# A graph network's last layer: wider products in the walk that merges edges into nodes

## The chip, the cores and the metric

The kernel runs on one core of a Trainium2 chip. The metric is the device time of one execution in microseconds, smaller is better. TensorE multiplies matrices, VectorE (DVE) and ScalarE (ACT) do elementwise work, GpSimd (POOL) issues gathers from device memory, SyncE (SP) issues plain transfers. All run side by side and wait for each other by semaphores.

## The reference

100,000 nodes with 32 features go through four residual graph layers; each sums something over the edges that end at a node. There are 50,000 edges, sorted by their end node `dst`. The last layer, on which the change works:

```python
loops = jnp.arange(n); src_all, dst_all = concat([src, loops]), concat([dst, loops])
deg = segment_sum(ones, dst_all, n)
h = (feature * rsqrt(deg)) @ W.T
agg = segment_sum(h[src_all], dst_all, n)
x = x + relu(agg * rsqrt(deg) + bias)
```

All values are f32.

## The kernel before

Edges stand in 49 chunks of 1024 (`NC`), each 8 tiles of 128 edges: 392 edge tiles. Nodes stand in 784 columns of 128, 16 to a chunk (`NODE_COLS`). Up to layer 3 the layers run one after the other; each has a loop over the 49 chunks in which GpSimd gathers 8 x 128 rows a chunk (L403), into a ring of four slots, and the other engines compute.

Layer 3 (`layer3`) has two overlapping works. In the chunk work TensorE turns the gathered rows (L448), VectorE scans them along the sorted edges (L466, L482, with a carry by TensorE, L476 and L477), TensorE turns the sums back and adds the edges' own rows (L2289, L2290), and VectorE scales them, adds the bias and leaves the new value of each edge's end node in `state` (L2366 to L2369). After 49 chunks `state` has a 128x32 tile for each of the 392 edge tiles.

The second work puts these values at the nodes: the *merge walk*. Edge tiles and node columns are both in the order of nodes, so a walk of 392 + 784 - 1 = 1175 steps meets every pair of an edge tile and a node column that can share nodes. A step is one f32 product, a 128x128 one-hot matrix (which edge ends at which node of the column) times the 128x32 `state` tile, whose number is read from a list into a register (`load_list`, L2217). Steps are taken in blocks of `STEP` = 16, one PSUM bank a block, step n of a block writing columns n, n+16, n+32, ... (L2299). For each block

- VectorE compares to make the 16 one-hot matrices (L2310), a ring of three, made two blocks ahead, and copies the block's 16 flags 32 times over (L2316);
- when TensorE has done the block, VectorE adds what the block before carried into the first step (L2326) and scans the bank along the steps of one edge tile (L2329) into one of 28 slots of `acc`;
- ScalarE copies the last step of each node column from `acc` into `picks`, 16 small copies a chunk of nodes from positions in a register list (L2267), and VectorE puts these over the nodes' base values where a node has edges (L2337, "choice"); SP stores the result and loads the next base, three buffers in turn.

The order is written out by hand. `step_turns` gives the turn of each block: the one after the chunk that holds the block's last edge tile. In a turn each engine does the chunk's work, then the block. Behind the last chunk only blocks are left, one a turn: 74 blocks in all, of which blocks 23 to 73 are issued behind the last chunk's work. The lists of the walk (which edge tile a step has, where a node column's last step stands in `acc`) are counted by VectorE in layer 2 (`dve_count`, `dve_plan`), a count a turn, and stored by SP.

Of the kernel before, what the change touches and what calls it, by code (L numbers as in the profile page):

```python
# [34 lines left out]
STEP = 16  # L35
ACCS = 28
HOTS = 3
# [151 lines left out]
def build(nc, d, NC):  # L189
# [4 lines left out]
    with ExitStack() as ctx:  # L194
# [31 lines left out]
        k.dst_rows = sb("dst_rows", [P, NC, Q])  # L226
        k.dst_index = sb("dst_index", [P, NC * Q], U32)
# [15 lines left out]
        k.state = sb("state", [P, NC, Q * F])  # L243
# [64 lines left out]
        k.hot_ready = signal("hot_ready")  # L308
        k.merged = signal("merged")
# [25 lines left out]
        with ExitStack() as first:  # L335
            def early(name, shape, dt=F32):
                return first.enter_context(nc.sbuf_tensor(name, shape, dt))

            k.line_same = early("line_same", [k.SP, LINE + 1])
            k.line_far = early("line_far", [k.SP, LINE + 1])  # L340
            k.line_fwd = early("line_fwd", [k.SP, k.SP])
            k.line_bwd = early("line_bwd", [k.SP, k.SP])
            k.line_far_fwd = early("line_far_fwd", [k.SP, k.SP])
            k.line_far_bwd = early("line_far_bwd", [k.SP, k.SP])
            k.line_ones = early("line_ones", [k.SP, k.SP])
            k.carry_col = early("carry_col", [k.SP, 1])
# [5 lines left out]
            k.alpha = early("alpha", [P, NC, 2 * Q])  # L352
            k.src_index = early("src_index", [P, NC * Q], U32)
# [12 lines left out]
            layer1_sums(k)  # L366
# [1365 lines left out]
class StepPlan:  # L1732


    def __init__(self, k, sb):
        self.low, self.count, self.start = sb("low", [P, k.TE]), sb("count", [P, k.TE], F16), sb("start", [P, k.TE])
        self.reached = sb("reached", [P, k.TE])
        self.number = sb("number", [P, k.PLANS])
        self.tiles, self.lasts = sb("tiles", [P, k.PLANS]), sb("lasts", [P, k.PICKS])
        self.rows = sb("rows_of_steps", [P, 3, k.PLANS], I32)  # L1740
        self.past = sb("past", [P, 2, k.PICKS])
        self.slots = sb("slots", [P, 3, k.PICKS], I32)


def dve_count(dve, order, plan, starts, at, out):


    order.settle(dve.tensor_scalar(plan.reached[:], starts[:], plan.number[:, at:at + 1], None, ALU.is_le))
    order.settle(dve.tensor_reduce(out, plan.reached[:], AX, ALU.add))


def dve_plan(dve, k, order, plan):


    ring = float(ACCS * STEP)
# [11 lines left out]
    order.settle(dve.tensor_scalar(plan.lasts[:], plan.lasts[:], 1.0, 0.0, ALU.subtract, ALU.max))  # L1767
    order.settle(dve.tensor_tensor(plan.lasts[:], plan.lasts[:], plan.number[:, 0:k.PICKS], ALU.add))
    turns = -(-k.STEPS // (ACCS * STEP))
    order.settle(dve.tensor_scalar(plan.past[:, 0, :], plan.lasts[:], ring, None, ALU.is_ge))  # L1770
    for n in range(2, turns + 1):
        order.settle(dve.tensor_scalar(plan.past[:, 1, :], plan.lasts[:], n * ring, None, ALU.is_ge))
        order.settle(dve.tensor_tensor(plan.past[:, 0, :], plan.past[:, 0, :], plan.past[:, 1, :], ALU.add))
    order.settle(dve.scalar_tensor_tensor(plan.lasts[:], plan.past[:, 0, :], -ring, plan.lasts[:], ALU.mult, ALU.add))
    order.settle(dve.tensor_copy(plan.slots[:, 0, :], plan.lasts[:]))
    order.note(dve.tensor_scalar(plan.slots[:, 1, :], plan.slots[:, 0, :], 4, 9, ALU.arith_shift_right, ALU.logical_shift_left))
    order.settle(dve.tensor_scalar(plan.slots[:, 2, :], plan.slots[:, 0, :], STEP - 1, None, ALU.bitwise_and))
    dve.tensor_tensor(plan.slots[:, 0, :], plan.slots[:, 1, :], plan.slots[:, 2, :], ALU.bitwise_or).then_inc(k.planned.sem, 1)


def layer2_first(k):
# [3 lines left out]
    with ExitStack() as ctx:  # L1785
# [20 lines left out]
        with nc.Block() as block:  # L1806
# [101 lines left out]
            def _(dve):  # L1908
# [4 lines left out]
                for turn in skewed(NC, LATEST, LEAD):  # L1913
# [20 lines left out]
                    if turn.at == 3:  # L1934
                        dve.wait_ge(*k.plan_loaded.at(3))
                        order.settle(dve.tensor_tensor(plan.start[:], plan.low[:], plan.count[:], ALU.add))
                    if 4 <= turn.at < 4 + k.PLANS:
                        dve_count(dve, order, plan, plan.start, turn.at - 4, plan.tiles[:, turn.at - 4:turn.at - 3])
                    if 4 + k.PLANS <= turn.at < PLANNED:
                        at = turn.at - 4 - k.PLANS  # L1940
                        dve_count(dve, order, plan, plan.low, at, plan.lasts[:, at:at + 1])
# [5 lines left out]
            def _(sp):  # L1947
# [20 lines left out]
                for turn in skewed(NC, LATEST, LEAD):  # L1968
# [23 lines left out]
                    if turn.at == PLANNED + 1:  # L1992
                        sp.wait_ge(*k.planned.at(1))
                        with nc.allow_non_contiguous_dma("a step's number lies on a partition"):
                            for table, data in ((k.step_edge, plan.tiles[:]), (k.step_rows, plan.rows[:, 0, :]),
                                              (k.node_slots, plan.slots[:, 0, :])):
# [224 lines left out]
def layer3(k):  # L2221
# [5 lines left out]
    with ExitStack() as ctx:  # L2227
# [10 lines left out]
        keep = sb("keep", [P, k.BLOCKS * STEP], BF16)  # L2238
# [7 lines left out]
        flags = k.step_ends[:].rearrange("p g n -> p (g n)").bitcast(BF16)[:, 0:HOTS * LINE].rearrange("p (b n) -> p b n", n=LINE)  # L2246
# [3 lines left out]
        with nc.Block() as block:  # L2250
# [8 lines left out]
            def _(act):  # L2259
                act.wait_ge(*k.lists_loaded.at(4))  # L2260
                for c in range(NC):
                    if c >= RING:
                        act.wait_ge(*k.chosen.at(c - RING + 1))
                    act.wait_ge(*k.steps_summed.at(node_block(k, c) + 1))
                    at = load_list(act, f"slot{c}", slots[c:c + 1, :], ACCS * LINE - LINE + STEP - 1)
                    for n in range(NODE_COLS):
                        last = act.activation(picks[:, c % RING, n, :], acc_all[:, bass.ds(at[n], F, STEP)], ACT.Copy)  # L2267
                    last.then_inc(k.picked.sem, 1)

            @block.tensor  # L2270
            def _(pe):
                state = k.state[:].rearrange("p c (q f) -> p (c q) f", f=F)
# [6 lines left out]
                for turn in range(turns[-1] + 1):  # L2279
# [12 lines left out]
                    for b in [b for b, at in enumerate(turns) if at == turn]:  # L2292
# [4 lines left out]
                        at = load_list(pe, f"row{b}", rows[b:b + 1, :], k.TE - 1)  # L2297
# [6 lines left out]
            def _(dve):  # L2304
                order = k.dve

                def one_hot(b):
# [6 lines left out]
                    if b >= HOTS:  # L2314
                        dve.wait_ge(*k.steps_summed.at(b - HOTS + 1))
                    order.note(dve.tensor_copy(flags[:, b % HOTS, :].rearrange("p (f s) -> p f s", s=STEP),  # L2316
                                               keep[:, b * STEP:(b + 1) * STEP].unsqueeze(1).to_broadcast([P, F, STEP])))

                def sum_steps(b):

                    first = steps[b % BANKS][:, 0::STEP]
                    dve.wait_ge(*k.merged.at(b + 1))
                    if b:
                        dve.wait_ge(*k.steps_summed.at(b))
                        before = acc[:, (b - 1) % ACCS, STEP - 1::STEP]
                        order.settle(dve.scalar_tensor_tensor(first, before, keep_first[:, b:b + 1], first, ALU.mult, ALU.add))  # L2326
                    if b >= ACCS:
                        dve.wait_ge(*k.picked.at(b - ACCS + 1))
                    dve.tensor_tensor_scan(acc[:, b % ACCS, :], flags[:, b % HOTS, :], steps[b % BANKS][:], 0.0, ALU.mult, ALU.add  # L2329
                                           ).then_inc(k.steps_summed.sem, 1)  # L2330

                def choose(c):
# [13 lines left out]
                order.note(dve.memset(keep[:, 0:1], 0.0))  # L2346
                order.settle(dve.tensor_tensor(keep[:, 1:], step_edge[:, 1:k.BLOCKS * STEP], step_edge[:, 0:k.BLOCKS * STEP - 1],
                                               ALU.subtract))
                first = keep[:].rearrange("p (b s) -> p b s", s=STEP)[:, :, 0]
                order.settle(dve.tensor_copy(keep_first[:], first))  # L2350
                order.note(dve.memset(first, 0.0))
# [6 lines left out]
                for b in range(HOTS - 1):  # L2358
                    one_hot(b)
                chosen = 0  # L2360
                for turn in range(turns[-1] + 1):
# [134 lines left out]
```

## Time and profile before

| | |
|---|---|
| median of 3 runs | 3848.07 us (3843.2 to 3850.02) |
| profiled execution | 3851.47 us, span 3849.3 us |
| busy over the span | TensorE 68%, weight loads 54%, VectorE 64%, ScalarE 24%, GpSimd 66% |
| chain, by line (of the span) | GpSimd gathers of layer 3 10.5%, walk's products 9.0%, issue 3.2% |

The page gives the busy share of each engine in 40 slices of the span, the granted clock of TensorE (1.00 is 2.4 GHz, 0.50 is 1.2 GHz), and the chain of work that ended last. PE stands for TensorE's matmul passes and PEld for its weight loads, which overlap them. An f32 product is recorded as two passes, each with a weight load of its own. Times of single rows are microseconds from the start of the span.

### The profile page before, as it was taken

The numbers are of one execution on the slowest core, as the hardware profiler recorded it, in microseconds if no ns is written. First come the engines' busy times: TensorE is split into PE (matmuls) and PEld (weight loads), VectorE is DVE, ScalarE is ACT, GpSimd is POOL, SyncE is SP. The second block draws the span as 40 slices with busy tenths as digits, with TensorE's granted clock in tenths as the row PEclk, the third lists the DMA queues.
The fourth block names the chain that finished last, engine by engine and source line by source line (L and its number), as shares of the span: only waits on it lengthen the run. The fifth ranks groups of instructions, "written<-read, shape, count | busy, mean of one in ns | idle before, by whom it ended". The sixth has DMA issues, their size and how long they took to land. (4 is left out here: it accounts for less than half of the span.)

```text
span 3849.3 us, 40088 instructions
## 1 busy us (share of the span) xinstructions
PE 2633.3 (68%) x11970; PEld 2064.1 (54%) x11970; DVE 2479.0 (64%) x5470; ACT 933.0 (24%) x2827; POOL 2555.5 (66%) x2563
## 2 busy tenths in 40 slices
PE   1992006666668898747689899676675666668999
PEld 0220004444446777536566566455554565658999
DVE  4997827777766666589834333688886444445665
ACT  0001213333322322212233333233332000001333
POOL 5777777777767777448777777777776777771000
PEclk9996555555568878665699999655655555555555
DMA  5103525454422222123254654333332111111222
GB/s 107 21 14 85 161 70 131 125 135 128 127 55 63 63 63 68 47 53 81 69 154 147 125 151 146 102 104 102 102 103 72 25 25 25 25 25 35 78 77 77
DMA packets 259326, 324.08 MB, mean 84 GB/s; under 512 B 61669, under 2 KB 145128, under 8 KB 259088
## 3 DMA queue, kind: packets, MB, share of 16 engines
q1 hardware_dynamic: 183526, 281.75, 23.8%
q0 software_dynamic: 75584, 39.74, 8.2%
q8 instruction: 100, 1.64, 0.2%
q14 instruction: 116, 0.95, 0.1%
HBM read 179.15 MB, written 142.52 MB: 84 GB/s over the span
## 5 line engine op out<-in xcount | busy, mean ns | idle before, releaser
L403 POOL DMA_INDIRECT dest_ring<-x,dst_index x392 | 409.0, 1043 | 155.6 <-issue 118.9
L2299 PEld LDWEIGHTS bank<-state,l_hot 128*128 128x128 f32 x2368 | 508.0, 333 | 0.0
L2299 PE MATMUL bank<-state,l_hot 128*128 x2368 | 506.3, 400 | 0.0
L403 POOL DMA_INDIRECT l_ring<-table,table_index x392 | 408.1, 1041 | 136.8 <-issue 119.2
L403 POOL DMA_INDIRECT l1a_ring<-table,table_index x392 | 392.9, 1002 | 135.1 <-issue 119.2
L403 POOL DMA_INDIRECT l2b_ring<-table2b,table_index x392 | 386.4, 986 | 124.5 <-issue 119.3
L403 POOL DMA_INDIRECT l_ring<-table,src_index x392 | 381.2, 972 | 126.1 <-issue 119.2
L403 POOL DMA_INDIRECT l2a_ring<-table,table_index x392 | 373.8, 953 | 122.5 <-issue 119.2
L2267 ACT ACTIVATE l_picks<-l_acc 128x32 f32 x784 | 120.3, 246 | 771.1 <-issue 565.7
L1168 PE MATMUL bank<-ident,l_n_rows 128*128 128x128 f32 x196 | 53.6, 429 | 261.7 <-ACT l_n_rows L1136 261.7
L1168 PEld LDWEIGHTS bank<-ident,l_n_rows 128*128 128x128 f32 x196 | 44.0, 261 | 262.9 <-ACT l_n_rows L1136 262.9
L2310 DVE TENSOR_TENSOR l_hot<-l_count,l_targets 128x2048 f32<-128x2048 f32 x74 | 168.6, 2279 | 0.1
L987 DVE TENSOR_SCALAR dest_hot_lo<-dest_iota_lo,dest_lo 128x784 bf16<-128x784 f16 x392 | 168.2, 429 | 0.0
L448 PE MATMUL bank<-ident,l_rows 128*128 128x128 f32 x98 | 33.8, 449 | 178.9 <-ACT l_rows L1125 178.9
L2326 DVE SCALAR_TENSOR_TENSOR bank<-l_acc,l_keep_first,bank 128x32 f32<-128x32 f32 x73 | 19.9, 273 | 189.0 <-PE bank L2299 189.0
L1039 PE MATMUL bank<-dest_hot_lo,dest_hot_hi 128*128 128x392 bf16 x392 | 134.2, 342 | 5.0
L1040 PE MATMUL bank<-dest_hot_lo,dest_hot_hi 128*128 128x392 bf16 x392 | 130.2, 332 | 0.0
L1383 PE MATMUL bank<-attn_parts,l1a_hidden 128*128 128x4 f32 x784 | 118.7, 283 | 16.3 <-ACT l1a_hidden L1361 16.1
L1383 PEld LDWEIGHTS bank<-attn_parts,l1a_hidden 128*128 128x128 f32 x784 | 115.8, 234 | 25.9 <-ACT l1a_hidden L1361 25.6
L1039 PEld LDWEIGHTS bank<-dest_hot_lo,dest_hot_hi 128*128 128x128 bf16 x392 | 37.7, 96 | 154.0 <-DVE dest_hot_lo L987 153.4
L448 PEld LDWEIGHTS bank<-ident,l_rows 128*128 128x128 f32 x98 | 14.2, 204 | 193.4 <-ACT l_rows L1125 193.4
L482 DVE TENSOR_TENSOR_SCAN l_sums<-same,bank 128x256 f32<-128x256 bf16 x98 | 73.6, 751 | 67.0 <-PE bank L477 67.0
(404 smaller groups left out, 6950.1 us busy)
## 6 DMA issues: line engine op xcount, KB each, us to landing
table<-dest_table SPq DMA_DIRECT2D x49, 264.0 KB
l_n_h<-table SPq DMA_DIRECT2D x49, 264.0 KB
dest_xin<-x SPq DMA_DIRECT2D x49, 256.0 KB, 3.0
l_n_x<-x SPq DMA_DIRECT2D x49, 256.0 KB, 4.1
nodes_after<-l_n_x SPq DMA_DIRECT2D x49, 256.0 KB, 3.3
table<-l_n_out SPq DMA_DIRECT2D x49, 256.0 KB
l1a_attr<-edge_attr SPq DMA_DIRECT2D x49, 256.0 KB
edge_gaps<-l1a_gap SPq DMA_DIRECT2D x49, 256.0 KB
```

Of the source, the lines that this page charges most:

```text
L403: pool.indirect_dma_start(out=ring[:, slot, q, :], out_offset=None, in_=table, in_offset=bass.IndirectOffsetOnAxis(ap=index[:, n * Q + q:n ...
L448: last = pe.transpose(columns[:, h * P:(h + 1) * P], rows[:, h * P:(h + 1) * P], k.ident[:])
L482: dve.tensor_tensor_scan(sums, flat(k.same[:, bass.ds(c, 1), 0:SPAN]), columns, carry, ALU.mult, ALU.add).then_inc(k.scanned.sem, 1)
L987: dve.tensor_scalar(hot_lo[:, q, :], iota_lo[:], lo[:, at], None, ALU.is_equal).then_inc(k.onehot.sem, 1)
L1039: pe.matmul(counts[0], hot_hi[:, q, :], hot_lo[:, q, 0:half], start=False, stop=False)
L1040: pe.matmul(counts[1], hot_hi[:, q, :], hot_lo[:, q, half:JN], start=False, stop=False).then_inc(k.counted.sem, 1)
L1168: last = pe.transpose(n_columns[:, part * P:(part + 1) * P], n_rows[:].rearrange("p n f -> p (n f)")[:, part * P:(part + 1) * P], k.ident[:])
L1383: last = pe.matmul(logit[:, h * Q + j * 4:h * Q + j * 4 + 4], hidden[:, m.place, part, j * SPAN + h * P:j * SPAN + (h + 1) * P], k.attn_pa ...
L2267: last = act.activation(picks[:, c % RING, n, :], acc_all[:, bass.ds(at[n], F, STEP)], ACT.Copy)
L2299: last = pe.matmul(steps[b % BANKS][:, n::STEP], hot[:, b % HOTS, n, :], flat(state[:, bass.ds(at[n], 1), :]), start=True, stop=True)
L2310: dve.tensor_tensor(hot[:, b % HOTS, :, :], count[:].unsqueeze(1).to_broadcast([P, STEP, P]), spread(targets[:, b * STEP:(b + 1) * STEP], ...
L2326: order.settle(dve.scalar_tensor_tensor(first, before, keep_first[:, b:b + 1], first, ALU.mult, ALU.add))
```

## The change

- A block has 14 steps, in a bank of 16 columns a feature. A product streams the step's edge tile and the two tiles before it in memory, 96 columns: the tile itself goes to column n, the two others to n+1 and n+2, where the next steps write over them; columns 14 and 15 keep such leftovers, and the flags there are zero. `state` gets two tiles of zeros ahead of it, and the list of tiles is kept in elements (times 32).
- ScalarE spreads the flags, one copy of 128x512 bf16 a block into four buffers, ahead of the picks of its round.
- VectorE makes the one-hot matrices one block ahead, in two buffers, and sums a block one round later; the choice follows the sums by a block as before.
- `acc` has 33 slots. Its positions are now counted by blocks, with one more count for each of 7 groups of 128 node columns. Two index tiles are freed after layer 1.

```diff
-STEP = 16
-ACCS = 28
-HOTS = 3
+STEP = 14
+COLS = 16
+WIDE = COLS - STEP + 1
+ACCS = 33
+HOTS = 2
...
-                        dve_count(dve, order, plan, plan.low, at, plan.lasts[:, at:at + 1])
+                        dve_count(dve, order, plan, plan.low, plan.number[:, at], plan.lasts[:, at])
+                        order.settle(dve.tensor_scalar(plan.lasts[:, at], plan.lasts[:, at], 1.0, 0.0, ALU.subtract, ALU.max))
+                        order.settle(dve.tensor_tensor(plan.lasts[:, at], plan.lasts[:, at], plan.number[:, at], ALU.add))
+                        dve_count(dve, order, plan, plan.blocks, plan.lasts[:, at], plan.block_of[:, at])
...
             def _(act):
                 act.wait_ge(*k.lists_loaded.at(4))
...
+                for b in range(k.BLOCKS + 2):
+                    if b < k.BLOCKS:
+                        if b >= 4:
+                            act.wait_ge(*k.steps_summed.at(b - 3))
+                        act.activation(flags[:, b % 4, :].rearrange("p (f s) -> p f s", s=COLS),
+                                       keep[:, b, :].unsqueeze(1).to_broadcast([P, F, COLS]), ACT.Copy).then_inc(k.flagged.sem, 1)
+                    while picked < NC and node_block(k, picked) < b - 1:
+                        c = picked
+                        if c >= RING:
+                            act.wait_ge(*k.chosen.at(c - RING + 1))
+                        act.wait_ge(*k.steps_summed.at(node_block(k, c) + 1))
...
                         for n in range(STEP):
-                            last = pe.matmul(steps[b % BANKS][:, n::STEP], hot[:, b % HOTS, n, :],
-                                             flat(state[:, bass.ds(at[n], 1), :]), start=True, stop=True)
+                            out = steps[b % BANKS][:].rearrange("p (f s) -> p s f", s=COLS)[:, n:n + WIDE, :][:, ::-1, :]
+                            last = pe.matmul(out, hot[:, b % HOTS, n, :],
+                                             state[:, bass.ds(at[n], WIDE * F)].rearrange("p (t f) -> p t f", f=F),
+                                             start=True, stop=True)
...
-                    if b >= HOTS:
-                        dve.wait_ge(*k.steps_summed.at(b - HOTS + 1))
-                    order.note(dve.tensor_copy(flags[:, b % HOTS, :].rearrange("p (f s) -> p f s", s=STEP),
-                                               keep[:, b * STEP:(b + 1) * STEP].unsqueeze(1).to_broadcast([P, F, STEP])))
...
+                    dve.wait_ge(*k.flagged.at(b + 1))
...
                     for b in [b for b, at in enumerate(turns) if at == turn]:
-                        if b + HOTS - 1 < k.BLOCKS:
-                            one_hot(b + HOTS - 1)
-                        sum_steps(b)
-                        while chosen < NC and node_block(k, chosen) < b:
+                        if b + 1 < k.BLOCKS:
+                            one_hot(b + 1)
+                        if b:
+                            sum_steps(b - 1)
+                        while chosen < NC and node_block(k, chosen) < b - 1:
                             choose(chosen)
                             chosen += 1
+                sum_steps(k.BLOCKS - 1)
```

## Rows read from the trace of the kernel before

**Rows 1.** The page's 40 slices of the span, busy tenths; PEclk: granted clock.

```profile
POOL 5777777777767777448777777777776777771000
PEclk9996555555568878665699999655655555555555
```

**Rows 2.** Chain of waits, from 3460 us on: start, us, what.

```profile
3483.93 3.43 DMA l_ring<-table,table_index
...
3492.87 348.01 PE bank L2299 x1632
```

**Rows 3.** Busy time by stage of layer 3: stretch, length, engines, clock, DMA share, GB/s.

```profile
2998.00:3484.00 486.00, 317.56 (x1368) 290.24 (x1367) 233.27 (x407) 0.00 (x0) 375.68 (x363) 0.50 0.13 25
...
3492.90:3841.00 348.10, 347.97 (x1632) 347.84 (x1631) 221.57 (x249) 117.93 (x768) 0.00 (x0) 0.50 0.23 71
3841.00:3849.30 8.30, 0.00 (x0) 0.00 (x0) 2.75 (x4) 2.42 (x16) 0.00 (x0) 0.50 0.17 63
```

**Rows 4.** TensorE's 4-column passes at both clocks: timeline, then busy time by stretch.

```profile
1122.76 3.58 PE L1383 MATMUL bank<-attn_parts,l1a_hidden 128*128 128x4 f32 x16 [0.46 <-ACT l1a_hidden L1361]
...
1135.65 1.85 PE L1383 MATMUL bank<-attn_parts,l1a_hidden 128*128 128x4 f32 x16
...
1122.80:1126.00 3.20, 3.20 (x16) 3.20 (x16) 2.22 (x6) 1.30 (x4) 2.59 (x3) 0.50 0.14 16
1135.70:1137.30 1.60, 1.60 (x18) 1.60 (x16) 1.06 (x5) 0.78 (x2) 1.29 (x2) 1.00 0.05 9
```

**Rows 5.** Busy time by stretch, layer 2's first and second part.

```profile
2261.00:2309.00 48.00, 45.25 (x264) 32.51 (x263) 16.87 (x40) 18.25 (x40) 36.41 (x39) 1.00 0.50 153
2549.00:2597.00 48.00, 33.36 (x133) 27.69 (x134) 40.17 (x89) 16.10 (x40) 36.71 (x38) 0.50 0.40 109
```

**Rows 6.** Timeline of TensorE in layer 1's sums: start, us, line, operation, count, idle before.

```profile
1690.24 1.16 PE L1654 MATMUL bank<-ident,l1b_msg 128*128 128x128 f32 x8 [0.40 <-POOL l1b_msg L1617]
...
1694.15 0.38 PE L476 MATMUL bank<-l1b_alone,l1b_carry 128*128 128x1 f32 x2 [2.25 <-DVE l1b_alone L466]
...
1695.12 1.98 PE L1654 MATMUL bank<-ident,l1b_msg 128*128 128x128 f32 x8 [0.36 <-POOL l1b_msg L1617]
1696.89 1.06 PE L1304 MATMUL bank<-w,l1b_sums 128*128 128x128 f32 x4
...
1699.99 1.16 PE L1654 MATMUL bank<-ident,l1b_msg 128*128 128x128 f32 x8 [0.35 <-POOL l1b_msg L1617]
```

**Rows 7.** Timeline of VectorE over one block of the walk's second half.

```profile
3601.98 0.27 DVE L2326 SCALAR_TENSOR_TENSOR bank<-l_acc,l_keep_first,bank 128x32 f32<-128x32 f32 x1 [2.31 <-PE bank L2299]
3602.28 1.22 DVE L2329 TENSOR_TENSOR_SCAN l_acc<-step_ends,bank 128x512 f32<-128x512 bf16 x1
3603.42 0.70 DVE L2337 COPY_PREDICATED l_base<-has_edges,l_picks 128x512 f32<-128x512 uint8 x1
3604.02 2.28 DVE L2310 TENSOR_TENSOR l_hot<-l_count,l_targets 128x2048 f32<-128x2048 f32 x1
3606.21 0.29 DVE L2316 COPY step_ends<-l_keep 128x512 bf16<-128x512 bf16 x1
```

**Rows 8.** Register loads of line 2217: count, duration ns min/median/max, first and last start.

```profile
L2217 PEldq TENSOR_LOAD <-l_rows x74: 1102/1440/1603, 2996.5 to 3830.1; - x74
L2217 ACTq TENSOR_LOAD <-l_slots x49: 1014/1027/1208, 3514.8 to 3842.5; - x49
```

**Rows 9.** Timeline of ScalarE in the same block.

```profile
3605.02 2.45 ACT L2267 ACTIVATE l_picks<-l_acc 128x32 f32 x16 [4.66 <-DVE l_base L2337]
```

**Rows 10.** Groups by line, count, busy us and mean ns; reductions of a count.

```profile
L2062 ACT ACTIVATE l2b_n_out<-bank 128x512 f32<-128x512 f32 x3 | 1.7, 581 | 0.2 <-PE bank L2089 0.2
...
L1749 DVE TENSOR_REDUCE l2a_lasts<-l2a_reached x7: 560/561/563, 2082.4 to 2143.5; 128x1 f32<-128x392 f32 x7
```

**Rows 11.** Timelines of VectorE and GpSimd around one one-hot of the gather half.

```profile
2999.70 2.28 DVE L2310 TENSOR_TENSOR l_hot<-l_count,l_targets 128x2048 f32<-128x2048 f32 x1
...
2999.20 0.94 POOL L403 DMA_INDIRECT l_ring<-table,table_index  x1 [0.30 <-issue]
3000.45 2.35 POOL L403 DMA_INDIRECT l_ring<-table,table_index  x1 [0.30 <-issue]
```

More of the change, by code:

```diff
@@ L308, in build @@
         k.hot_ready = signal("hot_ready")
+        k.kept = signal("kept")
+        k.flagged = signal("flagged")
         k.merged = signal("merged")
@@ L1765, in dve_plan @@
         order.settle(dve.tensor_tensor(plan.rows[:, 0, :], plan.rows[:, 0, :], plan.rows[:, part, :], ALU.bitwise_or))
[L1767 to L1772, printed above, removed]
-        order.settle(dve.tensor_tensor(plan.past[:, 0, :], plan.past[:, 0, :], plan.past[:, 1, :], ALU.add))
[L1774 to L1778, printed above, removed]
+    order.settle(dve.tensor_scalar(plan.rows[:, 0, :], plan.rows[:, 0, :], 5, None, ALU.logical_shift_left))
+    order.settle(dve.tensor_scalar(plan.block_of[:], plan.block_of[:], 1.0, None, ALU.subtract))
+    order.settle(dve.scalar_tensor_tensor(plan.lasts[:], plan.block_of[:], -float(STEP), plan.lasts[:], ALU.mult, ALU.add))
+    order.settle(dve.tensor_scalar(plan.past[:, 0, :], plan.block_of[:], float(ACCS), None, ALU.is_ge))
+    for n in range(2, -(-k.BLOCKS // ACCS) + 1):
+        order.settle(dve.tensor_scalar(plan.past[:, 1, :], plan.block_of[:], float(n * ACCS), None, ALU.is_ge))
+        order.settle(dve.tensor_tensor(plan.past[:, 0, :], plan.past[:, 0, :], plan.past[:, 1, :], ALU.add))
+    order.settle(dve.scalar_tensor_tensor(plan.block_of[:], plan.past[:, 0, :], -float(ACCS), plan.block_of[:], ALU.mult, ALU.add))
+    order.settle(dve.scalar_tensor_tensor(plan.lasts[:], plan.block_of[:], float(LINE), plan.lasts[:], ALU.mult, ALU.add))
+    dve.tensor_copy(plan.slots[:], plan.lasts[:]).then_inc(k.planned.sem, 1)
 def layer2_first(k):
@@ L1935, in _ @@
                         dve.wait_ge(*k.plan_loaded.at(3))
+                        order.note(dve.tensor_scalar(plan.blocks[:], plan.count[:], float(STEP), None, ALU.mult))
                         order.settle(dve.tensor_tensor(plan.start[:], plan.low[:], plan.count[:], ALU.add))
                     if 4 <= turn.at < 4 + k.PLANS:
-                        dve_count(dve, order, plan, plan.start, turn.at - 4, plan.tiles[:, turn.at - 4:turn.at - 3])
+                        at = slice(turn.at - 4, turn.at - 3)
+                        dve_count(dve, order, plan, plan.start, plan.number[:, at], plan.tiles[:, at])
                     if 4 + k.PLANS <= turn.at < PLANNED:
-                        at = turn.at - 4 - k.PLANS
-                        dve_count(dve, order, plan, plan.low, at, plan.lasts[:, at:at + 1])
+                        at = slice(turn.at - 4 - k.PLANS, turn.at - 3 - k.PLANS)
+                        dve_count(dve, order, plan, plan.low, plan.number[:, at], plan.lasts[:, at])
+                        order.settle(dve.tensor_scalar(plan.lasts[:, at], plan.lasts[:, at], 1.0, 0.0, ALU.subtract, ALU.max))
+                        order.settle(dve.tensor_tensor(plan.lasts[:, at], plan.lasts[:, at], plan.number[:, at], ALU.add))
+                        dve_count(dve, order, plan, plan.blocks, plan.lasts[:, at], plan.block_of[:, at])
                     if turn.at == PLANNED:
@@ L2237, in layer3 @@
         targets = sb("targets", [P, k.PLANS * P], BF16)
-        keep = sb("keep", [P, k.BLOCKS * STEP], BF16)
+        keep = sb("keep", [P, k.BLOCKS, COLS], BF16)
         keep_first = sb("keep_first", [P, k.BLOCKS])
@@ L2260, in _ @@
                 act.wait_ge(*k.lists_loaded.at(4))
[L2261 to L2268, printed above, removed]
+                act.wait_ge(*k.kept.at(1))
+                act.wait_ge(*k.turned.at(1))
+                picked = 0
+                for b in range(k.BLOCKS + 2):
[9 more added lines that the diff above has]
+                        act.wait_ge(*k.steps_summed.at(node_block(k, c) + 1))
+                        at = load_list(act, f"slot{c}", slots[c:c + 1, :], ACCS * LINE - LINE + STEP - 1)
+                        for n in range(NODE_COLS):
+                            last = act.activation(picks[:, c % RING, n, :], acc_all[:, bass.ds(at[n], F, COLS)], ACT.Copy)
+                        last.then_inc(k.picked.sem, 1)
+                        picked += 1
             @block.tensor
             def _(pe):
-                state = k.state[:].rearrange("p c (q f) -> p (c q) f", f=F)
+                state = k.state_padded[:]
                 pe.wait_ge(*k.shifted.at(1))
@@ L2312, in one_hot @@
                                       ).then_inc(k.hot_ready.sem, 1)
[L2314 to L2317 removed]
                 def sum_steps(b):
[L2321 removed]
+                    first = steps[b % BANKS][:, 0::COLS]
                     dve.wait_ge(*k.merged.at(b + 1))
@@ L2324, in sum_steps @@
                         dve.wait_ge(*k.steps_summed.at(b))
-                        before = acc[:, (b - 1) % ACCS, STEP - 1::STEP]
+                        before = acc[:, (b - 1) % ACCS, STEP - 1::COLS]
                         order.settle(dve.scalar_tensor_tensor(first, before, keep_first[:, b:b + 1], first, ALU.mult, ALU.add))
                     if b >= ACCS:
-                        dve.wait_ge(*k.picked.at(b - ACCS + 1))
-                    dve.tensor_tensor_scan(acc[:, b % ACCS, :], flags[:, b % HOTS, :], steps[b % BANKS][:], 0.0, ALU.mult, ALU.add
+                        dve.wait_ge(*k.picked.at(((b - ACCS) * STEP + STEP - 1) // NODE_COLS + 1))
+                    dve.wait_ge(*k.flagged.at(b + 1))
+                    dve.tensor_tensor_scan(acc[:, b % ACCS, :], flags[:, b % 4, :], steps[b % BANKS][:], 0.0, ALU.mult, ALU.add
                                            ).then_inc(k.steps_summed.sem, 1)
@@ L2345, in _ @@
                 dve.wait_ge(*k.lists_loaded.at(4))
[L2346 to L2351, printed above, removed]
+                edge = step_edge[:, 0:k.BLOCKS * STEP].rearrange("p (b s) -> p b s", s=STEP)
+                order.note(dve.memset(k.state_padded[:, 0:(WIDE - 1) * F], 0.0))
+                order.settle(dve.memset(keep[:], 0.0))
+                order.note(dve.tensor_tensor(keep[:, :, 1:STEP], edge[:, :, 1:STEP], edge[:, :, 0:STEP - 1], ALU.subtract))
+                order.note(dve.memset(keep_first[:, 0:1], 0.0))
+                order.settle(dve.tensor_tensor(keep_first[:, 1:], edge[:, 1:, 0], edge[:, 0:k.BLOCKS - 1, STEP - 1], ALU.subtract))
+                dve.sem_inc(k.kept.sem, 1)
                 order.note(dve.tensor_copy(count[:], count16[:]))
@@ L2357, in _ @@
                 dve.sem_inc(k.turned_used.sem, 1)
-                for b in range(HOTS - 1):
-                    one_hot(b)
+                one_hot(0)
                 chosen = 0
```

21 lines of the change are left out of this document (11 added, 10 removed).

## The prediction

> **What bounds the kernel now.** I read the slices of the page first, then the chain of waits, then busy times by stage, then one block of the last stage on each engine. The slices: GpSimd is busy to slice 36 and idle in the last three, while TensorE's granted clock is at the lower of its two levels (0.50, 1.2 GHz) from slice 30 on [rows 1]. So layer 3 has a half bound by gathers and a half without any. The chain agrees: up to 3483.93 it runs through GpSimd's gathers and their last landing, and from 3492.87 it is one piece of 348.01 us, the walk's 1632 matmul passes [rows 2]. (An f32 product is two passes, each with its weight load.) The table by stage says it once more: GpSimd is busy 375.68 of 486 us in the first half, the rest being gaps of 0.30 us at each issue; TensorE 347.97 of 348.10 in the second [rows 3, 11].
>
> In that second half ("the tail") 51 blocks of 16 steps run at 348.0/51 = 6.82 us each, or 213 ns a pass. The pass is not set by its 32 columns: passes of 4 columns take the same, 16 in 3.2 us at clock 0.50 [rows 4]. It is the load of 128x128 f32 weights. VectorE is busy 221.57 us of the tail, so it idles 126.5, 2.5 us a block [rows 3].
>
> **The change, part by part.** All against the profiled execution: 3851.47 us, of which the span is 3849.3. That run is 3.4 us above the median of the three, so I take 3.4 off at the end.
>
> *The clock, on which all hangs.* The wider products carry no new results: two of three column groups are overwritten by the next step. What they can do is change what TensorE is granted. Rows: 32-column passes back to back for 348 us are left at 0.50 [rows 3]. Layer 2's second part, by its code mostly transposes and products of 128 columns with pauses, TensorE busy 33 of 48, is left at 0.50 too [rows 5]. Twelve passes of 128 columns in a row (1695.12 to 1697.95) ran at the lower level, eight of them in 1.98 us, and the next such eight took 1.16 us, the higher level [rows 6]. Its first part, products of 128 to 512 columns, TensorE busy 45 of 48, holds 1.00 [rows 5]. Those twelve sent 12 x 128 = 1536 columns in 2.83 us, then next to none before 1699.99; the changed tail would send 96 every 213 ns without a pause, 1275 in the first stretch and some 900 in the second. So it lies close to the row, and on which side can't be told. Two things add: the tail begins right behind eight passes of 128 columns (the last chunk's), and once the clock is up the passes come faster. I take it that the clock rises within the first two blocks and stays; the other case is a rival.
>
> At 1.00 a weight-bound pass takes half: 18 passes in 1.6 us, most of them of 4 columns, against 16 in 3.2 [rows 4]; eight of 128 columns 1.16 against 1.98 [rows 6]. With 0.11 us a pass, 28 passes need 3.1 us. The Trainium skill ("TensorE: Matmul & The Clock Gate", section "LDWEIGHTS (loading the stationary operand)") gives a load by its columns over 1.2, with no clock in it. By that a weight-bound pass would gain nothing from a higher clock, and the tail would stay at 58 x 5.97 = 346 us. The 4-column passes disagree: twice as fast at 1.00. The same page ("What's actually happening") says that activity releases the throttle, without asking what kind; by that the present tail, never idle, would already run at 2.4 GHz. It is at 0.50 for all of it, so the measurement decides here as well.
>
> *Blocks in the tail.* A block of 14 is ready after 14b+13 < 8 x chunks. Block 26 (last tile 377, chunk 47) is issued behind chunk 48's work, as block 23 is now; so 84 - 26 = 58 blocks stand in the tail, 812 steps for 816.
>
> *VectorE per block.* Start to start in one block [rows 7]: carry-in 0.30 (3601.98 to 3602.28), scan 1.14, choice 0.60, one-hot 2.19, then the flags' copy 0.29. The copy goes to ScalarE. The one-hot shrinks to 14/16, about 1.93. The scan stays at 512 wide. The choice comes 7 times in 8 blocks (14 steps, 16 node columns a chunk). Sum: 0.30 + 1.14 + 0.52 + 1.93 = 3.9 us. That is above TensorE's 3.1, so VectorE is next late.
>
> *ScalarE per block.* Now: from a scan's end (3603.50) to the first pick 1.52 us, of which the register load is 1.03 [rows 8]; sixteen picks 2.45 us [rows 9]; together 4.0. The flags add one instruction of 512 elements, 0.58 by the nearest row (from PSUM, f32) [rows 10]. The picks of a block must be in before the choice of the next round. From a scan's end to the choice in the round after, VectorE needs 0.5 + 1.93 + 0.30 + 1.14 = 3.9, the picks 4.0 to 4.1: nearly equal, so VectorE waits some 0.1 to 0.2. If the flags lie beside the wait for the sum, a block takes 4.0 to 4.1; if they delay the load each time, 4.0 + 0.6 = 4.6. I take 4.1, nearer to the rows, and keep 3.9 and 4.6.
>
> *TensorE with two hot buffers.* From a block's end: one-hot 2.0, load of 14 row registers 1.1 to 1.6 [rows 8], passes 3.1, some 0.3 of semaphores: 6.5 to 7.0 for two blocks, 3.5 for one, under 4.1. It stands idle about 1 us in 4.1, once a block.
>
> *Tail summed.* Two blocks at the lower clock, 2 x 5.97 = 11.9, and 56 x 4.1 = 229.6: 241.5, against 348.0: -106.5. Bounds: 3.9 gives -118, 4.6 gives -78.
>
> *After the last pass.* Scan, load, 16 picks, choice, store: 8.3 us as now [rows 3], for the last chunk's picks still wait for the last block's sum. The lag of a block costs nothing there while VectorE gets to the last sum before TensorE is done; at most one more scan, choice and carry-in, +2. I take 0.
>
> *The gather half.* It is bound by GpSimd. A gather issue takes 0.94 us and 2.35 where a one-hot runs beside it [rows 11]: +1.41. Now 23 of these stand in the loop; with 14 steps 26 one-hots, each 0.27 shorter: 23 x 1.41 = 32.4 against 26 x 1.14 = 29.6, and one instead of two ahead of the loop (about 1.1): -4. Bounds 0 and -10 (where in an issue the one-hot falls decides). TensorE's 28 wide passes a block are no more than the 32 of now, and it is busy 318 of 486.
>
> *The plan in layer 2.* Seven more counts, each a comparison and a reduction of 0.56 [rows 10] with some small steps, about 1.3 us: 9 us of VectorE in a stage where it is busy 16.9 of 48 without them [rows 5] and GpSimd sets the pace. I take 0, at most +3. The moved tiles and the setup of the flags (a memset more, a one-hot less) lie beside the first four chunks' gathers, 40 us: 0; uncovered about 2 us. Chunk loads and stores speed up: 0.52 MB per 16/14 x 4.1 = 4.7 us is 112 GB/s, where 153 were moved elsewhere [rows 5]: 0.
>
> Sum: 3851.5 - 106.5 - 4 = 3741; less 3.4, **3738 us**.
>
> **Rivals.**
> *A, the clock stays at 0.50.* For it: the tail is nearer to the row that rose than above it, and 348 us at 0.50 show that a full queue alone is not enough. Against it: the eight 128-column passes at its start. A pass stays 213 ns (96 columns lie under the load, as 128 do: eight in 1.98 us, the ends overlapping [rows 6]), a block 5.97: 58 x 5.97 = 346.4, -1.6, with the gathers' -4: 3846 less 3.4 = 3842. No change that can be told. Loads that kept their time at the higher clock would end there too; by the 4-column passes [rows 4] that is 0.01 of its chance. It is the rule on LDWEIGHTS of the Trainium skill's page on TensorE, above.
> *B, ScalarE becomes the bound* at 4.6 us a block with picks: 11.9 + 56 x 4.5 = 264, 3760.
> *C, the clock rises and falls*, since TensorE idles once a block: with half of the blocks at either pace, (4.1 + 5.97)/2 = 5.0, 58 x 5.0 = 292, 3788. For it: behind eight passes in 1.16 us at 1690.24 TensorE did little but wait (2.25 us in one piece), and at 1695.12 it was at the lower level [rows 6]. Against it: 1 us in 4.1 is short beside that.
> *D, slower: the wide products don't fit under the load.* Their output goes to three interleaved columns in reverse, at a step of 16 floats; the trace has such writes at 32 columns only. Should a strided column cost twice one in a row, 96 would need 0.32 us a pass: 1624 x 0.32 = 520, +172 - 4: 4016 after the 3.4. At the lower clock it decides from 348.0/1624 = 0.214 us a pass (about 0.217 with the gathers' 4 us). Against it: 32 strided columns took no longer than the load.
>
> **How the numbers follow.** Forecast 0.66, A 0.09, B 0.14, C 0.06, D 0.05. The forecast's own range is 3721 to 3753 (3.9 to 4.3 us a block, gathers 0 to -10). From 3712 to 3800 lie nearly all of forecast and B and most of C, some 8 in 10. Faster by over 0.2% (7.7 us, what a measurement of this kernel can tell from no change): forecast, B, C and a little of A, 0.87. Within it: most of A, 0.07. Slower: D and a cold clock with a lag, 0.06.
>
> **What would show it.** Right: granted clock 1.00 in the tail, 28 passes a block in about 3.1 us, a block every 4.1, one-hots of 2.0 us, VectorE busy over 85% there and TensorE idle behind the one-hot, ScalarE some 3 of 4.1. Wrong: clock 0.50 and 5.97 us a block (A); VectorE waiting for the picks at every choice (B); the clock between (C); a 96-column pass above 213 ns (D); a gather half that is longer, not shorter.

## The result and the profile after

The changed kernel takes 3720.76 us (median of four runs, 3715.35 to 3722.97) against 3845.81 for the kernel before (four runs): ratio 0.9672, 95% interval 0.9655 to 0.9688, or -125 us. The forecast was 3738. The profiled execution takes 3715.35 us, span 3713.1; it lies 5.4 us below its median, while before's lay 5.7 above its own. So 11 of the 136.2 us between the two spans are left to the scatter of runs: layer 3's gathers start at 2946.3 instead of 2957.6 (2947.2 to 2954.1 in the eight kernels below), and 10.2 of these us are there already where layer 2's gathers start (1913.2 and 1923.4), ahead of the changed code. The stages of layer 3 give the difference of the medians by themselves: the tail (from TensorE's first pass of the walk behind the last chunk to its last) -120.0, the gather half -5.8 (527.3 to 521.5, from GpSimd's first issue to the end of its last), the end +0.9, together -124.9.

The page's slices, which answer to [rows 1]:

```profile
POOL 4777777777767777727877777777777677777200
PEclk9996555555557878765679989956655566666899
```

In the last three slices (37 to 39, counted from 0), in which GpSimd's work ends, the clock is now near the full level. Busy time by stage answers to [rows 3] (columns as there: TensorE, its weight loads, VectorE, ScalarE, GpSimd, clock, DMA share, GB/s); the last row is 48 us of the steady tail, twelve blocks:

```profile
2998.00:3470.00 472.00, 256.06 (x1316) 230.16 (x1316) 225.35 (x382) 15.71 (x25) 362.55 (x353) 0.65 0.13 25
3475.60:3703.80 228.20, 196.45 (x1625) 187.24 (x1624) 221.59 (x222) 144.11 (x807) 0.00 (x0) 0.99 0.33 106
3703.80:3713.10 9.30, 0.00 (x1) 0.00 (x0) 3.56 (x5) 5.10 (x33) 0.00 (x0) 0.72 0.33 114
...
3504.00:3552.00 48.00, 40.84 (x343) 38.94 (x343) 47.25 (x48) 33.73 (x193) 0.00 (x0) 1.00 0.39 126
```

The tail is 228.2 us, where it was 348.1, at clock 0.99. VectorE's work in it is what it was, 221.59 us against 221.57, but its share went from 64% to 97%: TensorE no longer sets the pace. In the steady stretch VectorE is busy 47.25 of 48 us, ScalarE 33.73.

The start of the tail on TensorE (start, us, line, operation, count, idle before):

```profile
3475.17 0.64 PE L2309 MATMUL bank<-l_own,ident 128*128 128x128 f32 x2
3475.59 4.94 PE L2319 MATMUL bank<-state,l_hot 128*128 x28
3480.75 3.36 PE L2319 MATMUL bank<-state,l_hot 128*128 x28 [0.21 <-issue]
3484.28 3.36 PE L2319 MATMUL bank<-state,l_hot 128*128 x28 [0.17 <-issue]
```

The first block of 28 passes takes 4.94 us, every later one 3.36 (the last pass's modelled end included). The clock record steps up once, at 3479.1, 3.5 us after the first wide pass, and stays up for 228.7 us.

One block on TensorE, VectorE and ScalarE, from the timeline (answers to [rows 7] and [rows 9]):

```profile
3601.71 3.36 PE L2319 MATMUL bank<-state,l_hot 128*128 x28 [0.60 <-issue]
3602.02 2.01 DVE L2331 TENSOR_TENSOR l_hot<-l_count,l_targets 128x1792 f32<-128x1792 f32 x1
...
3602.76 2.45 ACT L2285 ACTIVATE l_picks<-l_acc 128x32 f32 x16 [1.00 <-DVE l_base L2355]
3603.95 0.27 DVE L2343 SCALAR_TENSOR_TENSOR bank<-l_acc,l_keep_first,bank 128x32 f32<-128x32 f32 x1
3604.26 1.22 DVE L2347 TENSOR_TENSOR_SCAN l_acc<-step_ends,bank 128x512 f32<-128x512 bf16 x1
3605.12 0.61 ACT L2276 ACTIVATE step_ends<-l_keep 128x512 bf16<-128x512 bf16 x1
3605.39 0.71 DVE L2355 COPY_PREDICATED l_base<-has_edges,l_picks 128x512 f32<-128x512 uint8 x1
...
3605.99 2.01 DVE L2331 TENSOR_TENSOR l_hot<-l_count,l_targets 128x1792 f32<-128x1792 f32 x1
```

One-hot to one-hot is 3.97 us without a gap on VectorE, while TensorE waits 0.60 us at each block. ScalarE's picks end at 3605.21, before the choice at 3605.39, so they hold nobody up. They are late only behind the block that has no choice, once in eight. The groups by line from 3480 to the end (line, operation, count, busy and mean, idle before and its releaser), and the same wait up to 3703 (total, times, longest), say the same:

```profile
L2331 DVE TENSOR_TENSOR l_hot<-l_count,l_targets 128x1792 f32<-128x1792 f32 x56 | 112.6, 2011 | 0.3
L2347 DVE TENSOR_TENSOR_SCAN l_acc<-step_ends,bank 128x512 f32<-128x512 bf16 x59 | 72.0, 1220 | 2.0
L2355 DVE COPY_PREDICATED l_base<-has_edges,l_picks 128x512 f32<-128x512 uint8 x49 | 34.9, 713 | 7.3 <-ACT l_picks L2285 7.2
L2276 ACT ACTIVATE step_ends<-l_keep 128x512 bf16<-128x512 bf16 x55 | 33.2, 614 | 27.4 <-DVE l_acc L2347 27.4
...
DVE l_base L2355 <- ACT l_picks L2285: 2.4, 7, 0.4
```

Of the 7.2 us that VectorE waits for picks, 2.4 lie in the tail, in seven waits, 0.04 us a block; the other three waits belong to the last three choices, from 3703.97 on.

### The profile page after: what moved, and what is told of

Read it like the earlier page. It is cut to its first block and busy times, and to the rows that moved or that the text cites. A ratio compares the mean times of both kernels' runs of the same rounds, so it can differ in the third digit from the quotient of the medians.

```text
span 3713.1 us, 40186 instructions
## 1 busy us (share of the span) xinstructions
PE 2404.5 (65%) x11954; PEld 1833.7 (49%) x11954; DVE 2484.3 (67%) x5455; ACT 979.4 (26%) x2911; POOL 2541.8 (68%) x2563
## 5 line engine op out<-in xcount | busy, mean ns | idle before, releaser
L2319 PE MATMUL bank<-state,l_hot 128*128 x2352 | 319.0, 300 | 32.1 <-issue 31.9
L2319 PEld LDWEIGHTS bank<-state,l_hot 128*128 128x128 f32 x2352 | 309.5, 215 | 41.7 <-issue 41.5
L2276 ACT ACTIVATE step_ends<-l_keep 128x512 bf16<-128x512 bf16 x84 | 51.1, 618 | 525.2 <-DVE l_acc L2347 514.6
L2331 DVE TENSOR_TENSOR l_hot<-l_count,l_targets 128x1792 f32<-128x1792 f32 x84 | 169.0, 2012 | 0.5
L471 DVE TENSOR_TENSOR_SCAN l_alone<-same,bank 128x256 f32<-128x256 bf16 x98 | 66.8, 682 | 123.1 <-PE bank L453 123.1
L453 PE MATMUL bank<-ident,l_ring 128*128 128x128 f32 x98 | 27.4, 372 | 162.2 <-DMA l_ring<-table,table_index 162.2
L944 ACT ACTIVATE state<-dest_ring 128x256 f32<-128x256 f32 x49 | 20.1, 415 | 376.5 <-DMA dest_ring<-x,dst_index 345.9
```

Source lines behind the costliest of these rows:

```text
L453: last = pe.transpose(columns[:, h * P:(h + 1) * P], rows[:, h * P:(h + 1) * P], k.ident[:])
L471: dve.tensor_tensor_scan(t.alone[:], flat(k.same[:, bass.ds(c, 1), 0:SPAN]), columns, 0.0, ALU.mult, ALU.add).then_inc(k.scanned_alone.sem, 1)
L2276: act.activation(flags[:, b % 4, :].rearrange("p (f s) -> p f s", s=COLS), keep[:, b, :].unsqueeze(1).to_broadcast([P, F, COLS]), ACT.Copy ...
L2319: last = pe.matmul(out, hot[:, b % HOTS, n, :], state[:, bass.ds(at[n], WIDE * F)].rearrange("p (t f) -> p t f", f=F), start=True, stop=True)
L2331: dve.tensor_tensor(hot[:, b % HOTS, :, :], count[:].unsqueeze(1).to_broadcast([P, STEP, P]), spread(targets[:, b * STEP:(b + 1) * STEP], ...
```

## The experiments

Theory: the whole gain is TensorE's clock, which the wide products raise; behind it VectorE's list of work is the bound. Rivals: the gain comes from the smaller blocks, the lag or the flags on ScalarE; the clock rises through something else (the eight 128-column passes ahead of the tail); the pace after is ScalarE's or TensorE's.

**Narrow products, all else as changed** (e1_narrow):

```diff
+wide = 1
-out = ...[:, n:n + WIDE, :][:, ::-1, :]
+out = ...[:, n:n + wide, :][:, ::-1, :]
-state[:, bass.ds(at[n], WIDE * F)]
+state[:, (WIDE - wide) * F:][:, bass.ds(at[n], wide * F)]
```

> The changed kernel, but each step streams its own edge tile alone (32 columns); everything else stays as changed. Theory (the gain is TensorE's granted clock): the clock of the tail is back at 0.50, a block takes 28 x 0.2133 = 5.97 us, 58 blocks 346 us in place of 228, so some 118 us more than the changed kernel, about 3839 us, ratio to before 0.998. Rival (the gain is the regrouping: flags on ScalarE, sums one round late, blocks of 14): it stays near 3721 us, ratio 0.967.

3832.68 us, ratio 0.9971 [0.9962, 0.9981]. The whole tail, by stretch:

```profile
3475.00:3821.00 346.00, 346.00 (x1623) 345.89 (x1622) 227.15 (x223) 146.09 (x823) 0.00 (x0) 0.50 0.23 72
```

The clock is 0.50, a block takes 5.97 us and the tail 346.5. With the columns it is 228.2: 118.3 of the tail's 120.0 us come with them and the clock that they lift. The same eight 128-column passes stand ahead of this tail and lift nothing.

**Wide products alone, in the kernel before** (e2_before_wide): blocks of 16, flags on VectorE, sums in the same round, 128 columns a product (96, 64 and 32 in a block's last three steps).

```diff
-last = pe.matmul(steps[b % BANKS][:, n::STEP], hot[:, b % HOTS, n, :],
-                 flat(state[:, bass.ds(at[n], 1), :]), start=True, stop=True)
+wide = min(WIDE, STEP - n)
+out = ...[:, n:n + wide, :][:, ::-1, :]
+last = pe.matmul(out, hot[:, b % HOTS, n, :], state[:, WIDE - wide:, :][:, bass.ds(at[n], wide), :], ...)
```

> The kernel before with wider products alone: 128 columns a step (96, 64 and 32 in a block's last three, so that none passes the bank's 16 columns), blocks of 16, flags on VectorE, sums in the same round, one acc slot fewer for room. Theory: the clock of the tail goes to 1.00, VectorE then sets the block at 0.30 + 1.14 + 0.60 + 2.19 + 0.29 = 4.52 us, 51 blocks some 232 us in place of 348, about 3730 us, ratio 0.970. Rival (without the lag VectorE's wait for the block stands in the same round and gives most of it back): 3.6 us of passes and 4.5 of VectorE partly in a row, 6 us or more a block, above 3800 us.

3713.56 us, 0.9656 [0.9633, 0.968], with this tail:

```profile
3486.20:3707.40 221.20, 191.39 (x1633) 186.68 (x1632) 216.86 (x247) 115.63 (x752) 0.00 (x0) 0.99 0.34 110
```

The intervals overlap, so this one edit is worth all that the whole change is. A block of 16 takes 4.44 us, with VectorE busy 98% of the tail, so the wait that the rival put into each round is not there. The other parts together bring nothing that these intervals can tell; the next two runs say why.

**Flags back on VectorE** (e3_flags_dve), all else as changed:

```diff
-act.activation(flags[:, b % 4, :]..., keep[:, b, :]..., ACT.Copy)
+dve.tensor_copy(flags[:, b % 4, :]..., keep[:, b, :]...)
```

> The changed kernel with the flags copied by VectorE again (0.29 us a block) and not by ScalarE. Theory (VectorE sets the block of the tail): 3.95 + 0.27 to 0.29 a block, 57 blocks, +16 us, about 3737 us, ratio 0.971. Rival (the chain scan, register load, picks, choice sets the block, with VectorE just under it): ScalarE loses 0.61 us of work a block, the block stays at 3.95 us or falls, 3721 us or less, ratio 0.967.

3730.08 us, 0.9699 [0.9676, 0.9723]: 9 us more than the changed kernel by the medians. Blocks with a choice take 4.17 us instead of 3.97, and the tail 238.1. On VectorE:

```profile
3601.32 0.29 DVE L2333 COPY step_ends<-l_keep 128x512 bf16<-128x512 bf16 x1
3601.52 0.27 DVE L2343 SCALAR_TENSOR_TENSOR bank<-l_acc,l_keep_first,bank 128x32 f32<-128x32 f32 x1
```

The copy's 0.20 us, start to start, goes onto the block one for one: VectorE is the bound.

**Blocks of 16** (e4_sixteen), flags on ScalarE and the lag as changed:

```diff
-STEP = 14
-WIDE = COLS - STEP + 1
-ACCS = 33
+STEP = 16
+WIDE = 4
+ACCS = 31
...
+wide = min(WIDE, STEP - n)
```

> The changed kernel with blocks of 16 steps and products of 128 columns (96, 64 and 32 in a block's last three); 31 acc slots for room. Theory: clock 1.00 as before the edit; VectorE 0.30 + 1.14 + 0.60 + 2.19 = 4.24 us a block of 16 against 3.95 of 14; 51 blocks 217 us against 228, the gather half some 0 to 3 us longer: about 3711 us, ratio 0.965. Rival (ScalarE, which now has picks in every block, sets it at about 4.6 us): 51 x 4.6 = 235, about 3728 us, ratio 0.970.

3701.5 us, 0.9623 [0.96, 0.9647]: 19 us less than with 14 by the medians. A block takes 4.24 us, which is 0.265 a step, against 3.95/14 = 0.282. Carry-in and scan (1.44 us) are paid once a block, whatever its length, since the scan runs over 512 either way; one-hot and choice cost the same a step in both. The tail is 214.8 us, 13.4 less; the other 6 are within what two medians of different chips can tell. Against e2's 4.44 the 0.20 saved is the flags' copy once more, so nothing is left that the lag could have saved.

**Width in three steps** (e5_steps_wide): 32 columns to block 44, 64 from 45 to 61, 96 from 62.

```diff
+wide = 1 if b < 45 else 2 if b < 62 else 3
```

> The changed kernel with the width of a step's stream set by block: 32 columns up to block 44, 64 in blocks 45 to 61, 96 from block 62 on, all far behind the last chunk's 128-column passes. Theory 1 (96 columns back to back lift the clock by themselves): 0.50 and 5.97 us a block up to block 61, then 1.00 and 3.97 us a block within a block or two; 36 x 5.97 + 22 x 4.0 = 303 us in place of 228, about 3795 us. Theory 2 (the changed kernel's clock rose by the eight 128-column passes ahead of the tail, and 96 only hold it): 0.50 to the end, 58 x 5.97 = 346, about 3833 us. If 64 columns are enough, the clock rises at block 45: about 3760 us.

3789.89 us against 3840.89 for the kernel before on this chip (one run each). A stretch of each width:

```profile
3504.00:3552.00 48.00, 48.00 (x227) 48.00 (x226) 31.80 (x31) 21.18 (x120) 0.00 (x0) 0.50 0.22 72
3636.00:3684.00 48.00, 48.00 (x227) 48.00 (x226) 31.78 (x31) 21.53 (x123) 0.00 (x0) 0.50 0.25 80
3708.00:3756.00 48.00, 40.66 (x339) 38.81 (x340) 47.25 (x49) 33.88 (x190) 0.00 (x0) 1.00 0.38 122
```

Both 32 and 64 columns leave TensorE at 0.50, busy 48.00 of 48 us. The clock rises at 3695.9, 5.3 us into the first block of 96, and nothing but 64-column passes stands before that block. So it is the wide passes themselves that lift it, not the 128-column passes ahead of the tail, and not a full queue, which both narrower stretches had.

**Half of the one-hots** (e6_half_hot), so that VectorE has 0.93 us less to do in a block (the kernel leaves the other half of each block's merge out):

```diff
+made = STEP if b < 2 else STEP // 2
-dve.tensor_tensor(hot[:, b % HOTS, :, :], ... [P, STEP, P]
+dve.tensor_tensor(hot[:, b % HOTS, 0:made, :], ... [P, made, P]
```

> The changed kernel with half of each one-hot made (7 of a block's 14 steps; the other half keeps an old block's, which leaves that part of the merge out). VectorE then needs 3.95 - 0.96 = 3.0 us a block. Theory (VectorE alone sets the block now): it falls by 0.4 to 0.9 us, to the next bound, which I put at 3.4 us (scan, load and picks of one round and the rest of VectorE's round, 6.8 us for two blocks); 57 x 0.5, some 29 us less than the changed kernel, about 3692 us. Rival (ScalarE's round is as long as VectorE's, picks 2.45, load and gaps 1.0, flags 0.5): the block stays at 3.9 us, about 3717 us.

3664.74 us (one run). The tail is 199.1 us, 29.1 less, as expected; blocks alternate between 3.03 and 3.83 us, 3.43 in the mean. Now the picks are late at every second choice, and TensorE runs two blocks without a gap:

```profile
3561.00 6.69 PE L2319 MATMUL bank<-state,l_hot 128*128 x56 [0.24 <-issue]
...
3564.33 0.73 DVE L2356 COPY_PREDICATED l_base<-has_edges,l_picks 128x512 f32<-128x512 uint8 x1 [0.70 <-ACT l_picks L2285]
```

So the next bounds stand right behind VectorE, at 3.4. What nobody expected: the gather half fell by 24.5 us, from 521.5 to 497.0, though GpSimd's work was untouched. The 25 halved one-hots that lie beside gathers are 0.93 us shorter each, 23 together: the gathers gain about what the one-hots lose.

**One-tensor compares beside the gathers** (e7_beside), in e4's kernel: the one-hots of the first 26 blocks, which lie beside gathers, are made by 16 compares of a tensor with one column; the tail's as before. e8_beside_all does it for all.

```diff
+if b < BESIDE:
+    for n in range(STEP):
+        at = b * STEP + n
+        last = dve.tensor_scalar(hot[:, b % HOTS, n, :], count[:], targets[:, at:at + 1], None, ALU.is_equal)
```

> Blocks of 16 and products of 128 columns, clipped, as in the run with those; the one-hots of the 26 blocks that fall beside the gathers are made by 16 one-tensor compares each (count against one f32 column of targets) and not by one two-tensor compare; 29 acc slots for room. The two-tensor compare held a gather issue for 1.41 us (0.94 to 2.35). Theory (it is the two-tensor form that holds GpSimd): the issues go back to about 0.95, 25 x 1.4 = 35 us less, about 3668 us, ratio 0.953. Rival (any VectorE work of that length holds it, or the short compares hold it each time): nothing gained, 3702 us, ratio 0.962.

> The same with all one-hots made by 16 one-tensor compares, the tail's too. The nearest row is a compare of 392 columns in 0.40 us and one of 10 in 0.15; so 128 columns take 0.15 to 0.22, 16 of them 2.1 to 3.4 us pipelined, against 2.19. Theory: 3.0 us, the tail's block 5.05 against 4.24, 50 x 0.8 = +40 us against the run before this, about 3708 us. Rival (they pipeline to 0.13 each): 2.1, no change, about 3668 us.

e7: 3687.97 us, 0.9569 [0.9551, 0.9587], the fastest of all: 33 us below the changed kernel by the medians, 40 by the ratios (the kernel before took 3852.44 on this chip). e8: 3732.27, 0.9688 [0.9672, 0.9704]. GpSimd's gather issues, of the changed kernel, of e4 and of e7:

```profile
L408 POOL DMA_INDIRECT l_ring<-table,table_index x359 | 368.5, 1026 | 109.4 <-issue 109.4
```

```profile
L408 POOL DMA_INDIRECT l_ring<-table,table_index x361 | 372.4, 1032 | 110.0 <-issue 110.0
```

```profile
L409 POOL DMA_INDIRECT l_ring<-table,table_index x364 | 349.0, 959 | 111.0 <-issue 111.0
```

In e7 an issue takes 0.07 us less in the mean, with the same gap of 0.30 before it: the gather half goes from 523.0 to 495.8. Some 35 were expected, 27 came, and 3688 us in place of 3668.

The gain came near the theory's, but the reason that it gave, the two-tensor form, is not shown. One issue begins inside each one-hot of the gather half and ends 0.81 to 0.82 us behind it, in the kernel before (25), the changed one (27) and e4 (24). In e7 issues that begin inside a one-tensor compare are held in the same way: of 52 such issues, 27 end 0.81 to 0.82 us behind that compare, at most 0.13 us late, and the rest take 0.94 to 0.96. Here are one of e7's compares with its issue, and a scan of the kernel before, whose second input lies in PSUM, with its own:

```profile
3137.06 0.27 DVE L2336 TENSOR_SCALAR l_hot<-l_count,l_targets 128x128 f32<-128x128 f32 x1
3137.09 1.07 POOL L409 DMA_INDIRECT l_ring<-table,table_index  x1 [0.31 <-issue]
```

```profile
3048.25 1.22 DVE L2329 TENSOR_TENSOR_SCAN l_acc<-step_ends,bank 128x512 f32<-128x512 bf16 x1
3048.44 0.95 POOL L403 DMA_INDIRECT l_ring<-table,table_index  x1 [0.30 <-issue]
```

The scan, 1.22 us long, holds none of the 23 issues that begin inside it (0.94 to 0.95). So length alone doesn't hold an issue, and a compare of either form can, to its own end. What e7 shows is that sixteen pieces of 0.3 us hold it less than one piece of 2.28; what the form adds is open, for sixteen short two-tensor compares weren't run.

For the tail the compares are too dear, as VectorE's lines of e8 show:

```profile
L2336 DVE TENSOR_SCALAR l_hot<-l_count,l_targets 128x128 f32<-128x128 f32 x715 | 143.5, 278 | 0.0
```

715 compares in some 45 blocks are 3.2 us a block, where one two-tensor compare takes 2.3. The block takes 5.17 us instead of 4.24, the tail 260.6, and the gain is gone.

## Why the prediction was right

The measured 3720.8 lies 17 us below the forecast, at the lower edge of its own range (3721 to 3753): the tail was 13.3 us shorter than summed, the gather half 1.8, the median of the kernel before 2.3 below the one used; the end was 0.9 longer.

*The clock* (right, and the whole of the gain). It rose and stayed; a pass fell to nearly half, from 0.213 us start to start to 0.112. That it rises was a bet, not a result of the rows: the prediction says that on which side of its row the tail lies can't be told. The eight 128-column passes, which it counted in favour, weren't needed, as e5 shows. The time to the rise was taken as two blocks of 5.97; it was 3.5 us (2.0 to 5.3 in the seven other kernels with wide passes), so only one block, of 4.94, was slow.

*Rival A* is e1: the same kernel at 0.50 has blocks of 5.97 us and a tail of 346.5, where 346.4 had been worked out. The row of twelve 128-column passes behind which the clock rose [rows 6] had pointed the right way. The rival's other form, loads that keep their time at the higher clock, did not come: 28 passes took 3.36 us at 1.00, 0.12 a pass against 0.213. The Trainium skill ("TensorE: Matmul & The Clock Gate", section "LDWEIGHTS (loading the stationary operand)") gives a load by its columns without a clock in it; the trace differs by these two numbers, as the 4-column passes [rows 4] had.

*The block's period* (mechanism right, mis-sized). VectorE was to need 3.9 us and to wait 0.1 to 0.2 for the picks, so 4.1 was taken. VectorE needs 3.97 with a choice and 3.36 without; it waits 0.45 us in the one block behind the missing choice: (6 x 3.97 + 3.36 + 4.42)/8 = 3.95. In the others ScalarE's load and picks end 0.2 us ahead of the choice: from a scan's end they take 3.70 us (3601.51 to 3605.21), not 4.0 to 4.1, and the flags lie in ScalarE's wait for the scan and under the register load, so they delay nothing. Blocks two to six, which have no picks yet, run at 3.53 us, the pace that the prediction gave for two hot buffers (3.5). The tail came to 228.2 where 241.5 had been summed: 52 x 0.15 = 7.8 us from the period, 3.3 from the first two blocks (5.15 + 3.53 against 11.9), 4 x 0.57 = 2.3 from the other blocks without picks.

*Rival B* did not come: ScalarE costs 2.4 us in the tail, not 0.5 a block. *C* did not: TensorE idles 0.60 us in each block and the clock stays up for 228.7 us. *D* did not: a 96-column reversed output hides under the load at both clocks. At 1.00 its passes follow each other in 0.112 us, as the 4-column passes of [rows 4] do (the 18 of that row in 1.6 us are all that touch the stretch); at 0.50 the block of e5 in which 96 columns begin took 5.67 us, not more than the 5.97 before it.

*After the last pass*: 9.3 us, 0.9 above before, inside the 0 to 2 given. *The plan in layer 2* (0 taken): layer 2's first run of gathers, beside which it lies, took 492.3 us against 493.0.

*The gather half* (right in size, and its mechanism, issues held by one-hots, now shown). 392 issues took 1.041 us each before and 1.026 after; what they took beyond 0.944 sums to 38.1 and 32.3 us, which is the 5.8 us. By kernel it lies at 519.4 to 523.7 with blocks of 14 (four runs, e5's among them) and at 523.0 to 527.3 with 16 (three), so -4 is as good a figure as -5.8. e6 and e7 then take most of that excess away: 7.8 us is left in e6 and 6.5 in e7.

*What the prediction did not see*: that of its four parts only one mattered. It priced the blocks of 14 through VectorE's sum, but not against a block of 16 at the same clock: 0.282 us a step against 0.265, at least 13 us lost, more than the 9 that the flags' move gains. And it used the held gather issues as a term of 4 us, when they were a reserve of 27.

What is open: widths between 64 and 96 columns weren't tried. Nor were sixteen short two-tensor compares beside the gathers, or moving the choice or a part of the one-hots to GpSimd, which does nothing in the tail.

## What to carry to other kernels

Where TensorE runs back to back and the granted clock still reads 0.50, look at what each pass streams: passes bound by their weight load take more columns at no time, and here 96 instead of 32 nearly halved the pass. Once that bound is gone, price each companion edit at the new bound (here VectorE's list, where fewer steps a block cost more than the flags' move saved), not at the old one. And what an instruction holds up on another engine can matter more than its own length: sixteen short compares, dearer in sum than one long one, were better beside gathers and worse away from them.

## What the runs showed of the hardware

TensorE was busy without a gap for 346 us with 32 columns an f32 pass and stayed at 1.2 GHz (e1), and so it did for 17 blocks of 5.97 us with 64 (e5); with 96 it went to 2.4 GHz 3.5 us into the tail and stayed there with 0.60 us idle in every 4. In the gather half of the changed kernel the clock was up for 143 us of 521 (never before the change). The half's length did not follow it, 521.5 us against 519.5 in e1, where the clock never rose: GpSimd sets it.

A gather issue on GpSimd, 0.94 us alone, takes 2.04 in the mean when it begins inside a two-tensor f32 one-hot of 2.01 us on VectorE (27, the changed kernel) and 2.33 inside one of 2.28 (25, the kernel before); beside one-tensor compares it takes 0.98 (76, at most 1.07). The row pair of the changed kernel:

```profile
3038.68 2.02 DVE L2331 TENSOR_TENSOR l_hot<-l_count,l_targets 128x1792 f32<-128x1792 f32 x1
...
3038.98 2.53 POOL L408 DMA_INDIRECT l_ring<-table,table_index  x1 [0.30 <-issue]
3041.82 0.94 POOL L408 DMA_INDIRECT l_ring<-table,table_index  x1 [0.30 <-issue]
```

The issue that starts 0.3 us after the one-hot ends 0.8 us behind it. The Trainium skill ("SBUF — State Buffer", section "Who interferes with whom") says that a VectorE instruction with two SBUF inputs contends with a GpSimd instruction that reads SBUF, and one with a single input, outside the two-port modes, does not; the one-hots (two SBUF inputs, issues held) and the scan (one SBUF input, the other in PSUM, none held) agree, with the issue, which reads its indices, as the reader. The one-tensor compares of e7 hold an issue to their own end; by that section they would have to run in a two-port mode, which no run here shows.
